# Hardware loops in place of batch passes written out, in a fused two-layer kernel on one core

## The chip, the cores and the metric

The kernel runs on one core of a Trainium2 chip. The metric is device time in microseconds, the median of several runs. A core has TensorE (PE, matmuls), VectorE (DVE), ScalarE (ACT), GpSimd (POOL) and SyncE (SP, which here only issues transfers). Each engine has a sequencer that reads the engine's own program; the engines meet in semaphores alone.

## The reference, cut to what matters

Two layers over `x` of 4 batches x 512 tokens x 512 channels, each an attention followed by a feed-forward part:

```python
x = x + L0_xattn(layernorm(x), ctx, ctx, ...)  # 16 heads, 4 KV heads, rotary, causal softmax, @ w_out.T
x = x + L0_ffn(layernorm(x), ...)              # silu(gate) * up, DFF 1376, LoRA of 8 experts, top 2
x = x + L1_xattn(layernorm(x), ctx, ...)       # kv = ctx @ W_k.T + b; softmax(layernorm(x kv kv^T))
x = x + L1_ffn(layernorm(x), ...)              # 64 experts, top 8, capacity 128, F 192
```

All four parts are in f32. The first three work batch by batch; the last one works expert by expert over the tokens of all batches.

## The kernel before

The program is written engine by engine, with every wait by hand. Part one walks over the four batches (`B = 4`); part two is the loop over 64 experts, from 1112.6 us on, which is untouched.

Part one is software-pipelined over batches. After the attention of batch 0, each engine makes three passes, `b` = 0, 1, 2. A pass holds the first layer's feed-forward part of batch `b`, the first layer's attention of batch `b + 1`, and, interleaved with that attention, the second layer's attention and router of batch `b` (the parts under `tail`). The feed-forward part of batch 3 and `last_tail` follow behind the passes. In the kernel before the passes are a Python `for`, so each engine's program holds them three times over, with `b` a number in each.

Within a pass:

- The feed-forward part works over 11 chunks of 128 hidden channels (`NF = 11`). Its chunk loop is already a hardware loop (`Fori`) on every engine: L1640 is PE's, L834 ACT's, L1294 DVE's, L612 POOL's and L472 SP's. DVE and POOL run the first round of theirs, `two_chunks(0)`, ahead of the loop with constants. A round on DVE also does `list_round` (lines 310 to 313: `MAX8` into `next8`, `MATCH_REPLACE8` on `KEYS`, a copy into `LST`) and `front_q`, the rotary step of the next batch (lines 921 to 933), whose operands are addressed by the counter.
- The attention goes over four groups of heads. PE transposes the probabilities `P` and the stacked keys and queries (L1426, L1435) into a ring of three PSUM banks; ACT and DVE copy them out in turn (L689, L1056), and the order is written out in `turning_order`. DVE takes the row maxima of the scores (L1047, into `NM`), ACT takes the exponentials (L676, into `P`). Before it reuses a bank, PE waits in `free` (through `wait_out`, L388) for the copy that empties it, beside its wait for `P`.
- At the end of the attention DVE adds the residual, normalises into `XN` (L1001), and runs `keys` (L1202). The next pass begins with PE transposing `XN` (L1585), ACT rounding it into `XTH` (L798), and DVE taking the rest into `XTL` (L1221), which PE multiplies by `acH` and `acL` (from L1366 on).

Of the kernel before, what the change touches and what calls it, by code (L numbers as in the profile page):

```python
# [25 lines left out]
B, T, C = 4, 512, 512  # L26
# [54 lines left out]
def build(nc, x, ctx_in, w, out, hx, acc):  # L81
# [328 lines left out]

    def ring(a):

        if a == 0:
            return Ring(ALONE, (4, 5, 7), 0, 0, 0, 0)
        return Ring(BESIDE, (7, 4, 5), a, len(ALONE) - len(BESIDE) + len(BESIDE) * a,
                    *(turned_by(ALONE, by) - turned_by(BESIDE, by) + turned_by(BESIDE, by) * a for by in "ad"))

    with nc.Block() as block:
        @block.sync
        def _(sp):  # L420
            def load_batch(b):
                ctx_rows, x_rows = ((ap[b * T:(b + 1) * T, :] if isinstance(b, int) else ap[bass.ds(b * T, T), :])
                                    for ap in (ctx_in, x))
                sp.dma_start(CTX[:, :, :], rows(ctx_rows, NT)).then_inc(S["ctx_loaded"], 16)
                sp.dma_start(XIN[:, :, :], rows(x_rows, NT)).then_inc(S["x_loaded"], 16)

            load_batch(0)
            for dst, src in ((cq, w["cos_q"]), (sq, w["sin_q"]), (ck, w["cos_k"]), (sk, w["sin_k"])):
                sp.dma_start(dst[:, :, :], src).then_inc(tables_loaded, 16)
            for dst, src, n in ((wq_bc, w["wq"], C), (wkn_bc, w["wkn"], CKV)):  # L430
                sp.dma_start(dst[:, :], bcast(src, n)).then_inc(tables_loaded, 16)
            for dst, src in CONSTANTS:
                sp.dma_start(dst[(slice(None),) * len(src.shape)], src).then_inc(setup_loaded, 16)
            sp.dma_start(bk_col[:, :], w["bk"].rearrange("(p a) -> p a", a=1)).then_inc(setup_loaded, 16)
            for dst, src, n in ((gam, w["gamma"], T), (bet, w["beta"], T), (ebias, w["ebias"], E0)):
                sp.dma_start(dst[:, :], bcast(src, n)).then_inc(setup_loaded, 16)

            sp.wait_ge(setup_dve, 1)
            sp.dma_start(hx[NTOK:ROWS, :], ZR[:, :]).then_inc(S["hx_stored"], 16)
            sp.dma_start(out[NTOK:ROWS, :], ZR[:, 0:C]).then_inc(S["out_stored"], 16)  # L440
            for t in range(ROWS // P):
                sp.dma_start(acc[t * P:(t + 1) * P, :], ZR[:, 0:C]).then_inc(acc_zeroed, 16)
            sp.wait_ge(acc_zeroed, 16 * (ROWS // P))
            alone(sp, "sp")

            def feed(b):

                last = b == B - 1
                sp.wait_ge(S["pv_ps"], 1 + G * (b + 1))
                alone(sp, "sp")  # L450
                sp.wait_ge(S["x1_ready"], 1 + NT * (b + 1))
                alone(sp, "sp")

                sp.dma_start(WRAW[0][:, :], w["ffn"][0:P, :]).then_inc(w_loaded[0], 16)
                sp.dma_start(WRAW[1][:, :], w["ffn"][P:2 * P, :]).then_inc(w_loaded[1], 16)
                if not last:
                    sp.wait_ge(S["ctxT_ps"], 1 + b + 1)
                    alone(sp, "sp")
                    load_batch(b + 1)
                sp.wait_ge(S["key_ready"], 1 + b)  # L460
                alone(sp, "sp")
                sp.dma_start(revt[:, :], w["revt"][:, cols(b, T)]).then_inc(S["rev_loaded"], 16)

                def load_w(f, slot):

                    sp.wait_ge(S["wg_hi"], 1 + b * NF + f - 1)
                    sp.wait_ge(S["wg_lo"], 1 + b * NF + f - 1)
                    sp.wait_ge(S["wd_hi"], 1 + b * NF + f - 1)
                    sp.wait_ge(S["wd_lo"], 1 + b * NF + f - 1)
                    alone(sp, "sp")  # L470
                    sp.dma_start(WRAW[slot][:, :], w["ffn"][span(f, P), :]).then_inc(w_loaded[slot], 16)
                with sp.Fori(1, NF // 2) as i:  # L472
                    load_w(2 * i, 0)
                    load_w(2 * i + 1, 1)
                load_w(NF - 1, 0)

                sp.wait_ge(S["x3_ready"], 1 + NT * (b + 1))
                alone(sp, "sp")
                sp.dma_start(rows(out[span(b, T), :], NT), X[:, :, :]).then_inc(S["out_stored"], 16)
                sp.wait_ge(S["gates_ready"], 1 + b + 1)  # L480
                alone(sp, "sp")
                sp.dma_start(rows(hx[span(b, T), :], NT), HN[:, :, :]).then_inc(S["hx_stored"], 16)
            for b in range(B - 1):
                feed(b)
            feed(B - 1)
            sp.wait_ge(S["hx_stored"], 16 * (B + 1))
            sp.wait_ge(S["out_stored"], 16 * (B + 1))

        @block.gpsimd
        def _(pool):  # L490
# [87 lines left out]
                                   ALU.subtract).then_inc(S["oT_lo"], 1)  # L578

            def ffn(b):  # L580
                last = b == B - 1

                def hidden(f, slot):
                    pool.wait_ge(S["hid_ready"], 1 + b * NF + f + 1)
# [40 lines left out]
            split_output(0, G - 2)  # L625
            power(0, 1)

            for b in range(B - 1):
                a, turns = b + 1, ring(b + 1)
                ffn(b)  # L630
                pool.wait_ge(S["wg_lo"], 1 + (b + 1) * NF)
# [25 lines left out]
        def _(act):  # L657
# [200 lines left out]
            first_group(0)  # L858
            attention(0, ring(0), None)
            keys_values(0)  # L860
            for b in range(B - 1):
                ffn(b)
                first_group(b + 1)
                attention(b + 1, ring(b + 1), b)
                softmax_exp(b)
                keys_values(b + 1)
# [6 lines left out]
        def _(dve):  # L873
# [340 lines left out]
                dve.wait_ge(S["xn_ready"], 1 + NT * (a + 1))  # L1214

            def ffn(b):
                last = b == B - 1
                for t in range(NT):
                    dve.wait_ge(S["xT_hi"], 1 + NT * b + t + 1)
                    sl = slice(t * P, (t + 1) * P)  # L1220
# [123 lines left out]
            after_attention(0)  # L1344
            step.end()
            step.per = DVE_B
            for b in range(B - 1):
                step.base, step.n = KSTEPS["dve_first"] + b * DVE_B, 0
                turns = ring(b + 1)
                ffn(b)  # L1350
                attention(b + 1, turns, b)
                dve.wait_ge(S["lgt_ps"], 1 + b + 1)
                gates(b, bank(1, 0, NT * E1).rearrange("p (t e) -> p t e", t=NT))
                after_attention(b + 1)
                keys(b, 1)
                step.end()
# [6 lines left out]
        def _(pe):  # L1363
# [25 lines left out]
            def first_group(fb):  # L1389

                for item, bk in enumerate(FIRST_STACKS):
                    pe.wait_ge(S["stack_ready"], 1 + 5 * G * fb + item + 1)
                    if bk == 4 and fb > 0:
                        pe.wait_ge(S["x2_ready"], 1 + NT * (fb - 1) + 1)
                    for t in range(NT):
                        mm = pe.transpose(bank(bk, t * P, (t + 1) * P), ([KS] + QS)[item][:, t, :], ident[:, :])
                    mm.then_inc(S["stack_T"], 1)
# [1 line left out]
                scores(fb * G, 0)  # L1399
                pe.wait_ge(S["stack_sb_a"], 1 + 5 * fb + 5)  # L1400
                scores(fb * G, 1)
                if fb > 0:
                    pe.wait_ge(S["x2_ready"], 1 + NT * fb)

            def attention(a, turns, b):
# [287 lines left out]
            pe.wait_ge(setup_loaded, SETUP_LOADED)  # L1693
            first_group(0)
            attention(0, ring(0), None)
            for b in range(B - 1):
                ffn(b)
                first_group(b + 1)
                attention(b + 1, ring(b + 1), b)
# [330 lines left out]
```

## Time and profile before

| | us |
|---|---|
| median of three runs | 1473.25 |
| lowest, highest | 1470.62, 1477.61 |
| the profiled execution | 1470.62 |
| its span | 1468.8 |
| mean granted TensorE clock | 0.926 of full speed |
| start of the passes' code (first `XN` transposition of `b` = 0) | 134.6 |
| the same of `b` = 1, 2 and of batch 3 behind the loop | 385.5, 636.3, 887.0 |
| first row transposition of the experts | 1112.6 |

### The profile page before, as it was taken

The numbers are of one execution on the slowest core, as the hardware profiler recorded it, in microseconds if no ns is written. First come the engines' busy times: TensorE is split into PE (matmuls) and PEld (weight loads), VectorE is DVE, ScalarE is ACT, GpSimd is POOL, SyncE is SP. The second block draws the span as 40 slices with busy tenths as digits, with TensorE's granted clock in tenths as the row PEclk, the third lists the DMA queues.
The fourth block names the chain that finished last, engine by engine and source line by source line (L and its number), as shares of the span: only waits on it lengthen the run. The fifth ranks groups of instructions, "written<-read, shape, count | busy, mean of one in ns | idle before, by whom it ended". The sixth has DMA issues, their size and how long they took to land. (4 is left out here: it accounts for less than half of the span.)

```text
span 1468.8 us, 19951 instructions
## 1 busy us (share of the span) xinstructions
PE 1222.6 (83%) x6297; PEld 897.2 (61%) x6297; DVE 827.1 (56%) x1677; ACT 498.5 (34%) x1137; POOL 488.2 (33%) x539
## 2 busy tenths in 40 slices
PE   0798999877899987889998788998406999999990
PEld 0566777656677765667786566776204666666660
DVE  7674777575687668477766856664582222222220
ACT  1582312564222166422127633221202333333230
POOL 3530222733032362302236231111004555555531
PEclk9998999998999998889999899999657999999995
DMA  7002221000332100042200003230078999999946
GB/s 253 1 1 92 79 102 54 0 1 30 124 105 78 52 1 1 30 145 84 103 27 0 1 37 113 98 104 0 29 310 264 354 354 357 354 347 355 288 65 129
DMA packets 44659, 180.77 MB, mean 123 GB/s; under 512 B 5356, under 2 KB 8428, under 8 KB 35764
## 3 DMA queue, kind: packets, MB, share of 16 engines
q1 hardware_dynamic: 29732, 140.15, 25.2%
q0 software_dynamic: 14864, 39.85, 11.9%
q8 instruction: 31, 0.51, 0.1%
q14 instruction: 32, 0.26, 0.1%
HBM read 149.28 MB, written 34.90 MB: 125 GB/s over the span
## 5 line engine op out<-in xcount | busy, mean ns | idle before, releaser
L1816 PE MATMUL PS<-WE,XGT 128*128 128x384 f32 x512 | 194.9, 504 | 1.5 <-DVE HM L1926 0.8
L676 ACT ACTIVATE P<-PS,NM 128x512 f32<-128x512 f32 (+3 forms) x256 | 132.3, 537 | 51.4 <-DVE NM L1047 50.6
L1366 PE MATMUL PS<-XTH,WHI 128*128 128x512 f32 x352 | 142.7, 405 | 1.0 <-ACT SIL L817 1.0
L1367 PE MATMUL PS<-XTL,WHI 128*128 128x512 f32 x352 | 140.9, 400 | 0.0
L805 ACT ACTIVATE WHI<-WRAW 128x1280 fp32r<-128x1280 f32 x44 | 56.1, 1274 | 248.8 <-DMA WRAW<-in_ffn 248.8
L1368 PE MATMUL PS<-XTH,WLO 128*128 128x512 f32 x352 | 140.2, 398 | 0.0
L590 POOL CAST HH<-HID 128x512 fp32r<-128x512 f32 x44 | 28.1, 639 | 317.9 <-DVE HID L1269 317.9
L1225 DVE TENSOR_TENSOR WLO<-WRAW,WHI 128x584 fp32r<-128x584 f32 (+1 forms) x88 | 110.7, 1258 | 30.4 <-ACT WHI L805 18.2
L1047 DVE TENSOR_REDUCE NM<-PS 128x2 f32<-128x1024 f32 (+2 forms) x96 | 98.7, 1042 | 49.6 <-PE PS L1375 49.1
L1426 PE MATMUL PS<-ident,P 128*128 128x128 f32 x640 | 105.2, 305 | 22.2 <-ACT P L676 12.8
L1816 PEld LDWEIGHTS PS<-WE,XGT 128*128 128x128 f32 x512 | 88.2, 192 | 57.9 <-issue 23.5
L1933 DVE COPY HMT<-PS 128x256 f32<-128x256 f32 x64 | 27.2, 425 | 163.9 <-PE PS L1825 163.9
L1426 PEld LDWEIGHTS PS<-ident,P 128*128 128x128 f32 x640 | 81.0, 158 | 34.4 <-ACT P L676 17.7
L560 POOL TENSOR_TENSOR sm<-sm,mhalf 128x4 f32<-128x4 f32 x16 | 16.3, 1018 | 219.2 <-DVE sm L979 219.2
L1385 PE MATMUL PS<-KST,QST 128*128 128x512 f32 (+3 forms) x256 | 69.5, 377 | 16.3 <-ACT P L676 15.7
L1760 POOL DMA_INDIRECT XG<-hx,IDX x64 | 64.5, 1008 | 51.2 <-POOL IDX L1757 44.5
L1366 PEld LDWEIGHTS PS<-XTH,WHI 128*128 128x128 f32 x352 | 67.4, 192 | 18.3 <-ACT SIL L817 3.0
L1368 PEld LDWEIGHTS PS<-XTH,WLO 128*128 128x128 f32 x352 | 67.8, 193 | 16.7
L1367 PEld LDWEIGHTS PS<-XTL,WHI 128*128 128x128 f32 x352 | 67.8, 193 | 15.3
L1056 DVE COPY PT<-PS 128x512 f32<-128x512 f32 (+1 forms) x96 | 61.4, 639 | 25.7 <-PE PS L1426 25.5
L1869 ACT ACTIVATE SL<-PS 128x192 f32<-128x192 f32 x64 | 21.2, 331 | 154.7 <-PE PS L1816 154.7
L1368 PE MATMUL PS<-WHI,HL 128*128 128x512 f32 x176 | 69.6, 395 | 0.0
(273 smaller groups left out, 2768.0 us busy)
## 6 DMA issues: line engine op xcount, KB each, us to landing
WE<-in_we SPq DMA_DIRECT2D x64, 1152.0 KB, 8.0
WRAW<-in_ffn SPq DMA_DIRECT2D x44, 932.0 KB, 4.6
hx<-HN SPq DMA_DIRECT2D x4, 1152.0 KB, 4.4
acc<-HN SPq DMA_DIRECT2D x17, 256.0 KB, 5.3
XIN<-in_x SPq DMA_DIRECT2D x4, 1024.0 KB, 10.3
out<-X SPq DMA_DIRECT2D x4, 1024.0 KB, 4.2
out<-acc POOLq DMA_DIRECT2D x1, 4096.0 KB, 23.2
CTX<-in_ctx SPq DMA_DIRECT2D x4, 256.0 KB, 7.0
```

What stands on the lines that cost most here:

```text
L676: act.activation(prob(t, n), PS[:, c0:c0 + (t + 1) * P], ACT.Exp, bias=NM[:, c:c + 1], accum_out=SSUM[:, c:c + 1]).then_inc(S["p_ready"], 1)
L805: act.activation(WHI[slot][:, 0:WD], WRAW[slot][:, 0:WD], ACT.Copy).then_inc(S["wg_hi"], 1)
L1047: dve.tensor_reduce(NM[:, t * HPG + n0:t * HPG + n0 + nh], src, AX, ALU.max, negate=True).then_inc(S["s_max"], 1)
L1056: dve.tensor_copy(prob_T(t, n0, nh), src).then_inc(S["ring_d"], 1)
L1225: sig(dve.tensor_tensor(WLO[slot][:, a:z], WRAW[slot][:, a:z], WHI[slot][:, a:z], ALU.subtract), lo, b * NF + n + 1)
L1366: pe.matmul(dst, a[0], b_[0], start=first, stop=False, **kw)
L1367: pe.matmul(dst, a[0], b_[1], start=False, stop=False, **kw)
L1368: return pe.matmul(dst, a[1], b_[0], start=False, stop=last, **kw)
L1385: pe.matmul(PS[:, a:a + n_keys], QST[n0 + n][:, t * P:(t + 1) * P], KST[:, 0:n_keys], start=(a % 512 == 0), stop=False, skip_group_check=True)
L1426: mm = pe.transpose(bank(bk, c, c + P), prob(t, n0 + n)[:, j * P:(j + 1) * P], ident[:, :])
L1760: pool.indirect_dma_start(out=XG[s][:, :], out_offset=None, in_=hx, in_offset=bass.IndirectOffsetOnAxis(ap=IDX1[s][:, 0:1], axis=0),).then ...
L1816: mm = pe.matmul(bank(2 + s % 2, 0, 2 * F1), XGT[s % 2][:, k, :], WE[s][:, k * 2 * F1:(k + 1) * 2 * F1], start=(k == 0), stop=(k == KC - 1))
```

## The change

The three passes become one body in a hardware loop, on all five engines: `with engine.Fori(0, B - 1) as b`. The tests that compared `b` with a number are rewritten so that they also work for a loop counter: inside the loop `last` is false, `ring(b + 1)` takes the form with the tail, and `first_group(b + 1)` keeps the waits that it had for every batch but the first. The order of work on each engine, the operations and their tiles are as they were. The inner `Fori` loops now lie within the outer one, and their thresholds depend on both counters.

```diff
--- before.py
+++ after.py
@@ -410,7 +410,7 @@
 
     def ring(a):
 
-        if a == 0:
+        if isinstance(a, int) and a == 0:
             return Ring(ALONE, (4, 5, 7), 0, 0, 0, 0)
         return Ring(BESIDE, (7, 4, 5), a, len(ALONE) - len(BESIDE) + len(BESIDE) * a,
                     *(turned_by(ALONE, by) - turned_by(BESIDE, by) + turned_by(BESIDE, by) * a for by in "ad"))
@@ -445,7 +445,7 @@
 
             def feed(b):
 
-                last = b == B - 1
+                last = isinstance(b, int) and b == B - 1
                 sp.wait_ge(S["pv_ps"], 1 + G * (b + 1))
                 alone(sp, "sp")
                 sp.wait_ge(S["x1_ready"], 1 + NT * (b + 1))
@@ -480,7 +480,7 @@
                 sp.wait_ge(S["gates_ready"], 1 + b + 1)
                 alone(sp, "sp")
                 sp.dma_start(rows(hx[span(b, T), :], NT), HN[:, :, :]).then_inc(S["hx_stored"], 16)
-            for b in range(B - 1):
+            with sp.Fori(0, B - 1) as b:
                 feed(b)
             feed(B - 1)
             sp.wait_ge(S["hx_stored"], 16 * (B + 1))
@@ -578,7 +578,7 @@
                                    ALU.subtract).then_inc(S["oT_lo"], 1)
 
             def ffn(b):
-                last = b == B - 1
+                last = isinstance(b, int) and b == B - 1
 
                 def hidden(f, slot):
                     pool.wait_ge(S["hid_ready"], 1 + b * NF + f + 1)
@@ -625,7 +625,7 @@
             split_output(0, G - 2)
             power(0, 1)
 
-            for b in range(B - 1):
+            with pool.Fori(0, B - 1) as b:
                 a, turns = b + 1, ring(b + 1)
                 ffn(b)
                 pool.wait_ge(S["wg_lo"], 1 + (b + 1) * NF)
@@ -858,7 +858,7 @@
             first_group(0)
             attention(0, ring(0), None)
             keys_values(0)
-            for b in range(B - 1):
+            with act.Fori(0, B - 1) as b:
                 ffn(b)
                 first_group(b + 1)
                 attention(b + 1, ring(b + 1), b)
@@ -1214,7 +1214,7 @@
                 dve.wait_ge(S["xn_ready"], 1 + NT * (a + 1))
 
             def ffn(b):
-                last = b == B - 1
+                last = isinstance(b, int) and b == B - 1
                 for t in range(NT):
                     dve.wait_ge(S["xT_hi"], 1 + NT * b + t + 1)
                     sl = slice(t * P, (t + 1) * P)
@@ -1344,7 +1344,7 @@
             after_attention(0)
             step.end()
             step.per = DVE_B
-            for b in range(B - 1):
+            with dve.Fori(0, B - 1) as b:
                 step.base, step.n = KSTEPS["dve_first"] + b * DVE_B, 0
                 turns = ring(b + 1)
                 ffn(b)
@@ -1390,7 +1390,7 @@
 
                 for item, bk in enumerate(FIRST_STACKS):
                     pe.wait_ge(S["stack_ready"], 1 + 5 * G * fb + item + 1)
-                    if bk == 4 and fb > 0:
+                    if bk == 4 and not isinstance(fb, int):
                         pe.wait_ge(S["x2_ready"], 1 + NT * (fb - 1) + 1)
                     for t in range(NT):
                         mm = pe.transpose(bank(bk, t * P, (t + 1) * P), ([KS] + QS)[item][:, t, :], ident[:, :])
@@ -1399,7 +1399,7 @@
                 scores(fb * G, 0)
                 pe.wait_ge(S["stack_sb_a"], 1 + 5 * fb + 5)
                 scores(fb * G, 1)
-                if fb > 0:
+                if not isinstance(fb, int):
                     pe.wait_ge(S["x2_ready"], 1 + NT * fb)
 
             def attention(a, turns, b):
@@ -1693,7 +1693,7 @@
             pe.wait_ge(setup_loaded, SETUP_LOADED)
             first_group(0)
             attention(0, ring(0), None)
-            for b in range(B - 1):
+            with pe.Fori(0, B - 1) as b:
                 ffn(b)
                 first_group(b + 1)
                 attention(b + 1, ring(b + 1), b)
```

## Rows read from the trace of the kernel before

**Rows 1.** The page: span and busy time of each engine
```profile
span 1468.8 us, 19951 instructions
...
PE 1222.6 (83%) x6297; PEld 897.2 (61%) x6297; DVE 827.1 (56%) x1677; ACT 498.5 (34%) x1137; POOL 488.2 (33%) x539
```

**Rows 2.** Busy time by stretch: us, each engine's busy (instructions), PE clock, DMA
```profile
636.30:887.00 250.70, 224.75 (x1222) 174.72 (x1222) 177.83 (x334) 98.95 (x236) 79.53 (x86) 0.94 0.16 57
887.00:1020.00 133.00, 131.03 (x588) 104.95 (x588) 76.45 (x139) 32.89 (x43) 20.95 (x22) 0.98 0.21 74
...
769.20:882.90 113.70, 93.45 (x637) 69.11 (x635) 77.00 (x143) 66.71 (x193) 42.47 (x48) 0.91 0.05 18
```

**Rows 3.** Sequencer instructions of single lines: count, duration ns min/median/max, first and last start
```profile
L1640 PEldq ALU_OP  x20: 32/32/32, 173.8 to 1009.1; - x20
L1640 PEldq COMPARE_BRANCH  x20: 76/208/226, 173.9 to 1009.2; - x20
...
L388 PEldq EVENT_SEMAPHORE  x267: 51/51/51, 55.9 to 867.3; - x134
```

**Rows 4.** Timeline of PE at an inner back edge
```profile
988.61 0.39 PE L1368 MATMUL PS<-LXH,WLO 72*128 72x512 f32 x1
988.84 0.40 PE L1366 MATMUL PS<-HH,WHI 128*72 128x512 f32 x1
```

**Rows 5.** Timeline of PE and DVE at a batch boundary
```profile
887.04 3.45 PE L1585 MATMUL PS<-ident,XN 128*128 128x128 f32 x16 [5.25 <-DVE XN L1001]
890.24 0.32 PE L1366 MATMUL PS<-acH,XTH 128*128 128x152 f32 x1
...
888.38 0.68 DVE L1202 TENSOR_TENSOR KEYS<-PS,revt 64x512 f32<-64x512 f32 x1
889.10 1.42 DVE L1221 TENSOR_TENSOR XTL<-PS,XTH 128x512 fp32r<-128x512 f32 x2
```

**Rows 6.** Timeline of DVE: same code with constants and with registers
```profile
431.00 0.69 DVE L921 TENSOR_TENSOR XN<-XN,cosw 128x512 f32<-128x512 f32 x1
431.73 0.42 DVE L922 TENSOR_TENSOR XN<-XN,sinw 128x256 f32<-128x256 f32 x1
...
452.13 0.69 DVE L921 TENSOR_TENSOR XN<-XN,cosw 128x512 f32<-128x512 f32 x1
452.95 0.43 DVE L922 TENSOR_TENSOR XN<-XN,sinw 128x256 f32<-128x256 f32 x1
...
919.16 0.82 DVE L310 MAX8 next<-KEYS 64x8 f32<-64x640 f32 x1
920.13 0.08 DVE L312 MATCH_VALUE_LOAD KEYS<-next,KEYS 64x8 f32 x1
...
940.17 0.82 DVE L310 MAX8 next<-KEYS 64x8 f32<-64x640 f32 x1
941.14 0.08 DVE L312 MATCH_VALUE_LOAD KEYS<-next,KEYS 64x8 f32 x1
```

**Rows 7.** Waits from 769 to 887 us: total us, times, longest
```profile
ACT P L676 <- DVE NM L1047: 14.5, 8, 3.6
DVE NM L1047 <- PE PS L1375: 11.7, 9, 4.7
```

**Rows 8.** DMA queues over one pass: packets, MB, share
```profile
q8 instruction: 7, 0.11, 0.2%
q14 instruction: 8, 0.07, 0.1%
```

**Rows 9.** DMA queues, first stretch of the expert loop
```profile
q8 instruction: 2, 0.03, 0.2%
```

**Rows 10.** DMA queues, from its first to its last back edge
```profile
q0 software_dynamic: 10725, 26.40, 46.9%
q14 instruction: 2, 0.02, 0.0%
```

**Rows 11.** DMA issues: KB, median us to landing
```profile
wkn_bc<-in_wkn SPq DMA_DIRECT2D x1, 64.0 KB, 4.3
```

## The prediction

> **What bounds the kernel now.** I read the page first. The profiled execution spans 1468.8 us, and TensorE (PE) is the busiest engine at 83%, VectorE (DVE) next at 56% [rows 1]. Then the busy time by stretch, cut at the first transposition of `XN` of each batch: one pass of the loop that the diff rewrites takes 250.7 us, and there are three, so 752 us of the run lie in rewritten code. In a pass PE is busy 224.75 us. The feed-forward part is PE's alone (131.0 of 133 us, seen in the last batch), and the attention part is shared: in 113.7 us PE is busy 93.5, DVE 77.0, ScalarE (ACT) 66.7 [rows 2]. The experts (from 1112.6 on) and what lies between batch 3 and them are not touched. So a cost in the loop reaches the end only if it lengthens PE's feed-forward work, the hand-overs of attention, or the batch boundary.
>
> **What the change does to the instruction streams.** All five engines now run the pass from a hardware loop. No matmul, activation, vector operation or data DMA is added or removed, and no tile moves: every compute address in the pass is static or already depends on the inner counter. 
>
> **(1) The branch.** The inner loops show it: on PE a counter update of 32 ns and a branch of 208 ns [rows 3]. At PE's inner back edge (around 988.2) the matmuls keep their pitch: 988.61 to 988.84 is 0.23 us, as in the middle of the body [rows 4]. So behind long matmuls PE's sequencer is ahead, and the branch is free. At the outer back edge PE stands idle anyway, 5.25 us until 887.04, waiting for `XN`; ACT, POOL and SP have nothing due there. Only DVE is exposed: it runs `keys` at 888.38 and the first `XTL` of the next pass at 889.10, and the branch lies between them [rows 5]. I take 0.2 us for it, PE's 208 ns rounded as the longest such row. PE starts on that `XTL` at 890.24, and `XTL` takes 0.71 us, so DVE has 0.4 us in hand there. The bare branch costs nothing.
>
> **(2) The register instructions.** DVE has the same code in both forms, because the first round of `two_chunks` is written out with constants and the later ones are in a loop. `front_q` with constants: an operation of 0.69 us from 431.00, the next at 431.73, so a gap of 0.04. In the loop: 452.13 plus 0.69, next at 452.95, a gap of 0.13. But those operations also compute a register for their address, after the wait. Where only the threshold is a register, as in `list_round`, 919.16 plus 0.82 to 920.13 and 940.17 plus 0.82 to 941.14 leave the same 0.15 [rows 6]. The threshold is computed while the operation before runs. The outer loop adds only this second kind; I price each at 0, and at 0.09 us if its cover is gone.
>
> The cover is thinnest on PE in attention. There I count from the code about 100 runs of matmuls per pass that need a threshold of their own. The register work comes between them, and most of them are 3 or 4 transpositions long. All exposed would be 100 x 0.09 = 9 us a pass, 27 us in all: the upper bound. There is a bound below nothing too. A PE instruction with two waits now needs an extra 51 ns semaphore instruction (`free`, L388, 267 of them, so 67 in a batch) [rows 3]. With registers the instruction that computes the second threshold can carry the first wait in its place. If every one of the 67 were late and gained 51 ns, that would be 3.4 us a pass, -10 us in all. Between these I go by what ends the waits. Among the engines of the ring these are ACT for DVE's maximum (14.5 us, 8 times) and DVE for PE's scores (11.7 us, 9 times) [rows 7]: engines standing still, under whose wait a register instruction is free. I take 0.5 us a pass, some six hand-overs of 0.09, so 1.5 us. In the feed-forward part the inner loops already work from registers; a second term in the expression adds instructions under matmuls of 0.23 us pitch, and I price it at 0.
>
> **(3) Code loading.** A pass pulls 7 packets of code on queue q8 [rows 8]. The straight program moves on, and so far no load shows as a pause. The first stretch of the expert loop loads 2 such packets [rows 9], and from its first back edge to its last none comes on q8 any more [rows 10]: a body of two or three packets stays on chip. Whether one of 7 stays no row shows. If it doesn't, the jump waits for a load. The lower bound is 0; the upper one is the shortest landing of a transfer that I have, 4.3 us for `wkn_bc` [rows 11]. I take 1.5 us, nearer to nothing because a code packet is small (0.11 MB in 7). Two jumps back are taken (three passes). On PE such a load lies under its 5.25 us of idleness, on the others under waits too; on DVE it is 1.5 + 0.2 - 0.4 = 1.3 us a jump, 2.6 us in all.
>
> The Trainium skill (Runtime: NRT & Kernel Launch, Instruction fetch mechanics) says that a taken branch to code outside the two buffered pages stalls for a load, and that this speaks for unrolling. By that rule every engine with a long body stalls at both jumps; this is the rival "code" below. The empty q8 column of the expert loop neither confirms nor denies it for the longer body.
>
> **Sum.** 3 x 0.5 + 2 x 1.3 = 4.1 us. The profiled execution itself took 1470.6 us (span 1468.8 plus 1.8 around it), which makes 1474.7. It was the fastest of the three runs shown; their median is 1473.25. I forecast the median: 1473.25 + 4.1 = 1477.4, taken as 1477. I call 0.5%, 7.4 us, what a measurement of this kernel can tell from no change.
>
> **Rivals.**
> *Sequencer-bound attention* (slower). The register work no longer fits between short runs of PE. For it: transpositions are short, and each run is ruled by two thresholds. Against it: PE's idle time in attention, 20 us a pass, and the 0.15 that stayed 0.15. From about 30 exposed instructions a pass it costs 8 us in all; all exposed, 27 us: 1500.
> *Code* (slower). Each jump waits the full 4.3 us on DVE, 4.1 after its slack, and PE, if its own load takes longer than its 5.25 us, joins in; twice that is 8 us, and with TensorE granted its lower level (1.2 GHz) longer after the longer pause, some 12: 1483 to 1486. For it: the body is more than twice the longest that was seen to stay.
> *No stall at all* (same). The body stays or is fetched ahead: 1.5 us, 1475. It differs from my forecast by the 2.6.
> *Merged waits* (faster, the other side). The 51 ns saved at late ring banks outweigh everything: it decides the sign once more than about 27 of the 67 a pass are late (27 x 0.051 x 3 = 4.1), and gives at most 1473 - 10 = 1463. Against it: PE waits for `P` as well as for banks, and then the change of order gives the time back.
>
> **Chances.** My forecast with its small stall 0.45, no stall 0.18 (both within 0.5%), sequencer-bound 0.13, code 0.15, merged waits 0.09. A half of the merged-waits case stays under 0.5%, and a seventh of the other two does. So: faster 0.05, same 0.71, slower 0.24. The range leaves out the far end of the sequencer case and the far end of merged waits: 1466 to 1489.
>
> **What would show it.** In the profile after: a pass near 251.2 us against 250.7; attention near 114.2 against 113.7; the feed-forward part at 133; the inner matmul pitch at 0.23. PE's idle time before L1585 stays near 5.3 us, and the gap between `keys` (L1202) and `XTL` (L1221) on DVE is 0.3 at entry and near 1.7 at the two jumps. The counts of code packets tell whether the body stayed. I am wrong if attention grows by more than 2 us a pass (register work on the path), if DVE or PE pauses over 3 us at a jump, or if the feed-forward part grows at all, since that would mean PE's sequencer is not ahead.

## The result: slower by 1.5%, outside the forecast range

| | before | after |
|---|---|---|
| median of six runs, us | 1470.87 | 1493.87 |
| lowest, highest | 1467.99, 1477.61 | 1492.49, 1497.31 |
| the profiled execution's span, us | 1468.8 | 1494.7 |

The ratio is 1.0154 with a 95% interval of 1.0131 to 1.0178. The forecast was 1477 (1466 to 1489). Of all executions of the kernel before, one, in the second set below, ran in a slow state (2068 us at a mean granted clock of 0.582) and is in no ratio.

The page of the changed kernel, against [rows 1]: nothing is gained or lost in what the engines compute (x6297 on PE, x1677 on DVE). The rise of PE's busy time from 1222.6 to 1235.2 us comes from the same number of matmuls.

```profile
span 1494.7 us, 21203 instructions
...
PE 1235.2 (83%) x6297; PEld 906.7 (61%) x6297; DVE 827.1 (55%) x1677; ACT 498.2 (33%) x1137; POOL 484.7 (32%) x539
```

The busy time by stretch, as in [rows 2]: the three passes, then the attention of the last pass, then the 133 us behind the last `XN`.

```profile
136.70:387.45 250.75, 224.86 (x1222) 174.42 (x1223) 177.06 (x333) 98.87 (x236) 78.40 (x86) 0.94 0.16 57
387.45:649.42 261.97, 229.08 (x1223) 177.99 (x1223) 177.56 (x334) 99.03 (x236) 78.39 (x86) 0.92 0.16 55
649.42:911.72 262.30, 231.23 (x1222) 180.25 (x1222) 177.81 (x334) 98.96 (x236) 78.37 (x86) 0.91 0.16 55
793.50:907.58 114.08, 93.97 (x634) 69.42 (x632) 76.50 (x142) 66.64 (x193) 42.26 (x47) 0.90 0.05 18
911.68:1044.68 133.00, 131.37 (x588) 105.61 (x588) 75.73 (x138) 32.87 (x43) 20.92 (x22) 0.97 0.21 74
```

This table nearly gives the answer. The first pass runs the same code as the others, with all its registers, but it is entered from above. It takes 250.75 us, where the kernel before took 250.94 for `b` = 0. The second and third are entered by a jump back, and take 11.2 and 11.6 us more than before (250.77 and 250.71). That is 22.8 us for two jumps, and the medians differ by 23.0. (The two profiled executions differ by 25.9 us. Of the rest, 2.1 us lie ahead of the first pass, which starts at 136.70 in place of 134.62, and 1.2 us behind the last. Neither stretch was changed, and the start of the first pass scatters from 131.2 to 136.8 us over the profiles of all runs here.)

Next, one jump. Timeline of DVE in the changed kernel at the second jump:

```profile
650.93 0.68 DVE L1202 TENSOR_TENSOR KEYS<-PS,revt 64x512 f32<-64x512 f32 x1 [0.20 <-DVE XN L1001]
657.48 2.32 DVE L1221 TENSOR_TENSOR XTL<-PS,XTH 128x512 fp32r<-128x512 f32 x3 [5.88 <-issue]
```

"issue" in the bracket means that DVE waited for nothing that the profile shows: neither a semaphore nor data. Before, `XTL` followed `keys` at once:

```profile
637.68 0.68 DVE L1202 TENSOR_TENSOR KEYS<-PS,revt 64x512 f32<-64x512 f32 x1
638.39 2.18 DVE L1221 TENSOR_TENSOR XTL<-PS,XTH 128x512 fp32r<-128x512 f32 x3
```

The sequencer's own instructions on the line of the loop say where the 5.88 us lie. In the window of this jump the branch starts at 651.7, and the next instruction that the sequencer gets hold of comes 5.6 us after its end, at 657.4:

```profile
L1347 DVEq COMPARE_BRANCH  x1: 63/63/63, 651.7 to 651.7; - x1
L1347 DVEq FUSED_REGOPS  x1: 70/70/70, 657.4 to 657.4; - x1
```

On PE the same shows in the branch itself; over the whole run, two of its three (the taken ones) last 3.7 and 3.8 us:

```profile
L1696 PEldq COMPARE_BRANCH  x3: 74/3690/3808, 379.5 to 903.8; - x3
```

PE's timeline after this jump, then the same places before:

```profile
649.42 3.67 PE L1585 MATMUL PS<-ident,XN 128*128 128x128 f32 x16 [5.32 <-DVE XN L1001]
658.23 0.50 PE L1366 MATMUL PS<-acH,XTH 128*128 128x152 f32 x1 [5.14 <-DVE XTL L1221]
...
668.55 0.71 PE L1366 MATMUL PS<-XTH,WHI 128*128 128x512 f32 x1
```
```profile
639.65 0.47 PE L1366 MATMUL PS<-acH,XTH 128*128 128x152 f32 x1
...
645.67 0.43 PE L1366 MATMUL PS<-XTH,WHI 128*128 128x512 f32 x1
```

PE's idle time ahead of `XN` is what it was (5.32 against 5.27): its own load lies under it. But it now stands still a second time, for 5.14 us, until DVE's `XTL`. Measured from the pass's first transposition, the first `acH` matmul starts 8.81 us later (3.32 before), and the first chunk matmul 19.13 us later (9.34 before). So 5.5 us are lost to the stall, and the 48 matmuls between these two rows take 10.3 us instead of 6.0: another 4.3 us. The granted clock tells why. Stretches of the changed kernel: `XN`'s transpositions, and the 11.3 us from the first `acH` matmul on.

```profile
649.42:652.90 3.48, 3.48 (x16) 3.27 (x16) 1.99 (x4) 1.79 (x3) 0.00 (x0) 0.50 0.99 383
658.10:669.40 11.30, 11.17 (x50) 11.07 (x51) 4.08 (x8) 0.20 (x1) 0.00 (x0) 0.50 0.00 1
```

Between these two stretches the clock had already been back: it is 1.00 from 653.5 to 656.0 us, 0.93 from 656 to 657, and 0.50 again from 657.0 on, while PE stands still. So the matmuls begin at a clock that fell a second time, during the pause.

In the kernel before, the clock was 0.50 over `XN`'s transpositions too, and back at 0.97 in the stretch behind them:

```profile
636.33:639.80 3.47, 3.47 (x17) 3.47 (x18) 3.37 (x6) 1.79 (x3) 0.00 (x0) 0.50 0.98 377
640.30:651.30 11.00, 11.00 (x72) 9.90 (x72) 6.53 (x28) 1.69 (x3) 0.00 (x0) 0.97 0.25 92
```

A clock of 0.50 is TensorE's lower level, 1.2 GHz. Of the third pass's 11.6 us, 5.5 are thus the pause and 4.3 the lower clock in these 48 matmuls; of the other 1.8, 0.9 lie in the first five matmuls behind them, which still run at the lower clock (2.12 us against 1.19), and I haven't resolved the rest.

### The profile page after: what moved, and what is told of

Read it like the earlier page. It is cut to its first block and busy times, and to the rows that moved or that the text cites. A ratio compares the mean times of both kernels' runs of the same rounds, so it can differ in the third digit from the quotient of the medians.

```text
span 1494.7 us, 21203 instructions
## 1 busy us (share of the span) xinstructions
PE 1235.2 (83%) x6297; PEld 906.7 (61%) x6297; DVE 827.1 (55%) x1677; ACT 498.2 (33%) x1137; POOL 484.7 (32%) x539
## 3 DMA queue, kind: packets, MB, share of 16 engines
q0 software_dynamic: 14864, 39.85, 11.9%
## 5 line engine op out<-in xcount | busy, mean ns | idle before, releaser
L1426 PE MATMUL PS<-ident,P 128*128 128x128 f32 x640 | 103.1, 302 | 21.4 <-DVE PT L1056 11.2
## 6 DMA issues: line engine op xcount, KB each, us to landing
XIN<-in_x SPq DMA_DIRECT2D x4, 1024.0 KB, 10.3
```

Source lines behind the costliest of these rows:

```text
L1426: mm = pe.transpose(bank(bk, c, c + P), prob(t, n0 + n)[:, j * P:(j + 1) * P], ident[:, :])
```

## The experiments

All ratios are against the kernel before, run on the same chip at the same time (medians of it: 1471.26, 1471.77 and 1470.33 us in the three sets). A ratio is estimated from all executions of a pair, so it can differ from the quotient of two medians; where that matters, both are given.

**One engine at a time.** First everything but DVE as loops, then DVE alone.

```diff
 # dve_flat: the changed kernel with
-            with dve.Fori(0, B - 1) as b:
+            for b in range(B - 1):
 # dve_rolled: the kernel before with
-            for b in range(B - 1):
+            with dve.Fori(0, B - 1) as b:
```

> The changed kernel, with the pass loop of DVE alone written out three times again; the other four engines keep their hardware loop. Theory (DVE's stall behind its jump back sets everything; what PE, ACT, POOL and SP lose at theirs lies under waits): the time goes back to that of the kernel before, 1471 to 1474 us, a ratio of 1.000 +- 0.002, and all three passes take 250.7 to 251 us. Rival A (any engine's jump or the registers cost as much): it stays above 1485 us. Rival B (the others' stalls are hidden by DVE's today and come out once it is gone; PE's own stall of 3.7 us is near its idle time of 5.3 us): some 2 us a jump, 1475 to 1478 us.

> The kernel before, with the pass loop of DVE alone as a hardware loop; the other four engines are written out. Theory (DVE's stall sets everything): as slow as the whole change, 1491 to 1497 us, a ratio of 1.014 to 1.017, and passes two and three take 262 us each against 250.8 for the first; DVE pauses 5.6 us between the end of its keys and its first XTL. Rival (the engines' code loads get in each other's way, since all five jump within 2 us of each other, and the pause of DVE is long only for that): the pause shrinks to some 2 us and the time is 1475 to 1480 us.

Measured: dve_flat 1474.43 us, ratio 1.0032 (1.0008 to 1.0055); dve_rolled 1495.14 us, ratio 1.0157 (1.0140 to 1.0174). The third pass of dve_flat, then that of dve_rolled and its DVE at the first jump:

```profile
636.69:887.37 250.68, 225.23 (x1222) 175.00 (x1223) 177.90 (x334) 98.83 (x236) 80.89 (x86) 0.94 0.16 58
```
```profile
650.35:913.16 262.81, 231.06 (x1222) 180.33 (x1223) 177.74 (x334) 98.69 (x236) 78.23 (x86) 0.92 0.15 55
```
```profile
395.73 2.32 DVE L1221 TENSOR_TENSOR XTL<-PS,XTH 128x512 fp32r<-128x512 f32 x3 [5.89 <-issue]
```

DVE's loop alone costs all that the change costs, and its pause is just as long when no other engine jumps. The interval of dve_flat leaves out 1.0, although its passes are as before. Three of its nine executions took 1479.5 to 1484.3 us at a mean granted clock of 0.920 to 0.922, the other six 1472.5 to 1475.6 us at 0.925 to 0.928, and what set the three apart wasn't profiled. So a rest of 0.1 to 0.5% for the other four engines isn't excluded by this run. The one with the rotated loop, below, has these four loops as well, and its interval leaves room for 0.3% at most.

**Is the second half of the cost TensorE's clock?** One kernel keeps PE busy while DVE stalls, the other pauses DVE without any outer loop.

```diff
 # dve_rolled_pe_busy: dve_rolled with, behind PE's XN transpositions,
+                if b in (1, 2):
+                    for _ in range(50):
+                        pe.transpose(bank(3, 384, 512), ident[:, :], ident[:, :])
 # delay_long (46) and delay_short (12): the kernel before with, ahead of DVE's first XTL,
+                if b in (1, 2):
+                    for k in range(46):
+                        dve.memset(next8[:, :], 0.0).then_inc(S["pause"], 1)
+                        dve.wait_ge(S["pause"], 1 + (b - 1) * 46 + k + 1)
```

> The run with DVE's loop alone, plus 50 filler transpositions of the identity on PE, at batches 1 and 2, between its XN transpositions and its wait for XTL; they write PSUM columns that nothing reads. They fill PE's wait for DVE. Theory (of the 11.3 us a jump, 5.6 are DVE's pause and the rest is TensorE at its lower granted clock afterwards): the pause stays at 5.6 us, the clock part goes, passes two and three take 256 to 258 us, and the whole 1482 to 1485 us. Rival (the rest is not the clock but work of DVE or ACT that is late): passes two and three stay at 262 us, the whole at 1491 to 1497 us.

> The kernel before, without any outer loop, with 46 memsets of eight columns on DVE, each waiting for the one before, ahead of the first XTL of batches 1 and 2: a pause of DVE of about 5.8 us that has nothing to do with code. Theory (the jump costs what any such pause at that place costs): each pause costs about 11 us, passes two and three take 262 us, the whole 1490 to 1497 us. Rival (the loop costs something besides, such as slower code supply for the rest of the pass): each pause costs 5.4 to 6 us (the pause less 0.4 us of slack), and the whole is 1482 to 1485 us.

Measured: dve_rolled_pe_busy 1486.8 us, ratio 1.0129 (1.0090 to 1.0168), four times from 1480.7 to 1496.5; delay_long 1496.95 us, ratio 1.0177 (1.0160 to 1.0194). Of the first, its profiled execution (1480.73 us): passes two and three, and the clock behind the `XN` transpositions of the third.

```profile
384.02:641.58 257.56, 231.65 (x1273) 181.11 (x1273) 177.75 (x334) 98.97 (x236) 78.30 (x86) 0.94 0.16 56
641.58:897.29 255.71, 229.52 (x1272) 179.31 (x1272) 177.75 (x334) 98.86 (x236) 78.30 (x86) 0.95 0.16 56
...
645.00:651.00 6.00, 6.00 (x55) 5.82 (x54) 1.35 (x2) 1.68 (x3) 0.00 (x0) 1.00 0.57 199
651.00:660.00 9.00, 9.00 (x63) 8.21 (x63) 6.19 (x28) 0.20 (x1) 0.00 (x0) 1.00 0.00 1
```

DVE's pause is still 5.8 us, but the clock is at 1.00 and the third pass costs 5.0 us instead of 12.1 (262.81 in dve_rolled), and the second 6.8 instead of 11.9: about the pause alone. So the mechanism stands in the passes that I can see. But the median of the four runs lies 6 us above the profiled one, outside the 1482 to 1485 us that I expected, and where the others lost time stays open, since only this one was profiled. Of delay_long, its DVE at the second pause, and the clock behind it:

```profile
648.19 5.69 DVE L1220 MEMSET next<- 64x8 f32 x46
```
```profile
653.00:666.00 13.00, 11.34 (x51) 11.15 (x52) 5.32 (x16) 0.20 (x1) 0.00 (x0) 0.50 0.01 5
```

Passes two and three take 262.4 and 261.6 us (first `XN` transpositions at 383.73, 646.10 and 907.69). A pause of the same length with no outer loop costs the same 11 to 12 us, so nothing else about the loop is needed to explain its passes. The median lies 3 us above that of the changed kernel. In the profiled execution the unpaused boundary of batch 3 also costs 5.7 us, which would more than make that up (587.5 us from its first `XN` transposition to the end of the span; in the kernel before 1468.8 - 887.04 = 581.8 [rows 1, 5]).

> The kernel before, with 12 chained memsets instead of 46 on DVE ahead of the first XTL of batches 1 and 2: a pause of 1.5 us, the size of the load that the prediction assumed. Theory (such a pause costs its length less the slack of 0.4 us and leaves TensorE's clock alone): 1.1 us each, 1473 to 1475 us, a ratio of 1.0015. Rival (a pause at this place costs about twice its length whatever it is, as 5.7 us cost 12): 3 us each, 1477 to 1478 us, a ratio of 1.004.

Measured: 1485.7 us, ratio 1.0061 (1.0031 to 1.0091), and in two groups: four of ten times lie at 1473.9 to 1475.0 us, six at 1485.3 to 1490.6. By the median both expectations miss, though the four fall where the theory put them. (The quotient of the medians is 1.0095; with two groups of executions neither figure describes a typical one.) The profiled execution (1486.79 us) has a pause of either kind. The two pauses, and the clock from 1.8 us after the first began and from 3.5 us after the second; the last row is the stretch behind the `XN` transpositions of batch 3, where nothing pauses DVE:

```profile
389.24 1.44 DVE L1220 MEMSET next<- 64x8 f32 x12
...
641.48 1.44 DVE L1220 MEMSET next<- 64x8 f32 x12
```
```profile
391.00:395.00 4.00, 3.54 (x32) 3.54 (x32) 3.86 (x5) 1.61 (x2) 0.00 (x0) 0.96 0.81 278
...
645.00:649.00 4.00, 4.00 (x21) 4.00 (x21) 2.36 (x4) 0.00 (x0) 0.00 (x0) 0.50 0.26 91
900.95:912.45 11.50, 11.50 (x53) 11.21 (x53) 3.69 (x7) 1.96 (x3) 0.00 (x0) 0.50 0.03 10
```

With the clock back at 0.96 the pass took 252.2 us; with the clock at 0.50 it took 258.1. The same 1.44 us pause costs 1.5 or 7.4 us, although PE waits 0.64 us for `XTL` behind either. And the boundary of batch 3 stayed low too, without a pause of its own; it did so in delay_long as well, but not in the kernel before. So the clock can be late to come back at a boundary, which costs about 6 us; it doesn't take a long pause for that, nor any pause of DVE, as batch 3 shows. Behind the long pauses it was low each time in the profiles of the changed kernel, dve_rolled and delay_long. The 1.5 us load that the prediction assumed could have met a late clock as well. The kernel before has such executions too: in the second set 6 of its 28 took 1476.6 to 1483.6 us at a mean granted clock of 0.917 to 0.922, the others 1468.2 to 1474.1 us at 0.924 to 0.929. That these six had one late return each is likely and not shown, since none of them was profiled. What decides it at a single boundary stays open.

**Hide the stall.** DVE's loop is rotated: its jump back moves into the attention, where DVE waits for PE.

```diff
-            with dve.Fori(0, B - 1) as b:
-                ffn(b); attention(b + 1, ring(b + 1), b); ...
+            middle = first_half(0)                 # up to the last group's normalising
+            with dve.Fori(0, B - 2) as b:
+                second_half(b, middle)
+                first_half(b + 1)
+            second_half(B - 2, middle)
```

> All five engines keep their hardware loop, but DVE's is rotated: its jump back lies in the middle of the attention, ahead of the last group's normalising, where DVE waits some 9 us for PE. DVE then makes two rounds with one jump back; the order of its work is unchanged. Theory (what a jump costs depends on what hides it, and a code load of 5.6 us fits under 9 us of waiting): the time goes back to that of the kernel before, 1470 to 1475 us, and the passes take 250.7 to 251 us. Rival A (the load begins only once PE's result has come, since the sequencer stops at the wait ahead of the jump): one jump costs its 5.6 us in the attention, 1477 to 1482 us. Rival B (registers and branches cost, not the place): it stays above 1485 us.

Measured: 1472.82 us, ratio 1.0012 (0.9992 to 1.0031): no measurable difference from the kernel before. The sequencer at the jump, then DVE's timeline there:

```profile
L1365 DVEq COMPARE_BRANCH  x1: 63/63/63, 611.1 to 611.1; - x1
L1365 DVEq FUSED_REGOPS  x1: 88/88/88, 613.9 to 613.9; - x1
```
```profile
611.01 0.69 DVE L1056 COPY PT<-PS 128x512 f32<-128x512 f32 x1 [2.74 <-PE PS L1438]
620.94 0.69 DVE L1080 TENSOR_TENSOR OT<-PS,UN 128x512 f32<-128x512 f32 x1 [9.24 <-PE PS L1468]
```

The load still happens, and takes 2.8 us; it ends at 613.9, and DVE has nothing to do until 620.94. All five engines are loops here, so registers, branches and the other four loads are measured together. They cost nothing that shows: the three passes of the profiled execution add up to 752.8 us against 752.4 (251.0, 251.3 and 250.4 us), and the interval of the ratio ends at 0.3%. But why 2.8 us here and 5.6 at the batch boundary? The two places differ in what the DMA engines do. First dve_rotated while its load lasts, then the changed kernel during its second pause (the last two figures are the DMA engines' busy share and GB/s):

```profile
611.10:613.90 2.80, 2.14 (x32) 0.94 (x32) 0.60 (x1) 0.00 (x0) 0.00 (x0) 1.00 0.01 3
```
```profile
651.70:657.40 5.70, 1.39 (x7) 0.99 (x5) 0.00 (x0) 2.67 (x4) 0.00 (x0) 0.80 0.83 286
```

**The load by itself.** Two programs measure it, without the kernel around it.

```python
for n in sizes:
    with engine.Fori(0, 3) as r:          # on PE in the second program: 2 rounds
        for i in range(n):
            one(i).then_inc(s, 1)         # a memset of 128x1, a copy of it, or a transposition
        engine.wait_ge(s, 1 + r * n + (k + n - 1))
```

> A program that computes nothing of the reference and writes zeros: on DVE, ACT, POOL and PE in turn, one engine at a time, a hardware loop of three rounds around a body of n equal small operations (n = 96, 160, 256, 384, 512 and 768 on DVE; the first five on ACT and POOL; 64, 128, 256, 512 and 768 transpositions on PE, two instructions each). Read is the gap between the last operation of a round and the first of the next. Theory (a body that doesn't fit into what the engine keeps must be fetched again at the jump): up to 160 or 256 instructions the gap stays under 0.5 us, and above it is 3.5 to 6 us, about the same for every longer body. Rival (the stall grows with the body, or exists only where data transfers or the other engines' loads stand in the way): the gap is under 1 us for all sizes, or it grows with n.

> Again a program that computes nothing of the reference and writes zeros: loops of three rounds around n small operations, first on DVE alone (n = 256, 384, 512), then on DVE (the same) and ACT (256, 384) while SyncE keeps transfers of 512 KB from DRAM to SBUF under way, and at the end on PE two rounds each of 1024, 1280 and 1536 transpositions without transfers. The jumps of the program without transfers cost 3.0 us on DVE and 2.5 us on ACT, those of the changed kernel 5.6 and 4.2 us in the middle of the batch's transfers. Theory (a code load shares the DMA engines with the data and queues behind it): with transfers the gap of 384 and 512 instructions grows from 3.0 to 5 us or more on DVE and from 2.6 to 4 us or more on ACT; that of 256 stays at 0.5 us. Rival (the kernel's longer gap comes from where its body lies in the code, so that the jump needs two loads): 3.0 and 2.6 us as without transfers. PE: no gap up to 768 transpositions so far; if it keeps a body by its size too, a gap of 2 us or more appears at one of the three sizes.

Measured on DVE without transfers, at the first jump of each loop: first n = 256, then 384 with its second pause, 512 and 768 (the number in the bracket is the gap).

```profile
43.52 1.02 DVE L53 MEMSET V<- 128x1 f32 x35 [0.53 <-DVE V L53]
...
66.29 1.25 DVE L53 MEMSET V<- 128x1 f32 x43 [3.03 <-issue]
68.62 0.42 DVE L53 MEMSET V<- 128x1 f32 x14 [1.09 <-issue]
...
114.00 1.10 DVE L53 MEMSET V<- 128x1 f32 x38 [2.97 <-issue]
...
178.34 0.96 DVE L53 MEMSET V<- 128x1 f32 x33 [3.24 <-issue]
```

Up to 256 operations the gap is 0.5 us; from 384 on it is 3.0 to 3.2 us, whatever the length, with another 1.1 to 1.6 us some 40 operations later. From there on a gap of 0.3 us follows every 128 operations, so this second pause is probably the wait for the next packet of code, which no run shows by itself. ACT and POOL have the same bound: no gap over 0.5 us at 256, and 2.6 and 2.9 us at 384. DVE again, with transfers of 380 GB/s: n = 256, then 384, and the load of that stretch.

```profile
145.18 0.88 DVE L59 MEMSET V<- 128x1 f32 x30 [0.53 <-DVE V L59]
...
173.17 1.08 DVE L59 MEMSET V<- 128x1 f32 x37 [6.25 <-issue]
177.98 2.06 DVE L59 MEMSET V<- 128x1 f32 x72 [3.73 <-issue]
```
```profile
160.00:240.00 80.00, 0.00 (x0) 0.00 (x0) 41.99 (x1477) 0.00 (x0) 0.00 (x0) 1.00 0.99 382
```

With the DMA engines full the same jump costs 6.2 us. At the kernel's boundary they are nearly full (383 GB/s at its start, 286 over the pause), and its 5.6 us lie near the loaded figure and far from the quiet one. The traces also show what grows. At four jumps (the first at n = 384 in either program, that of dve_rotated, the first of dve_rolled) the code packet ahead of DVE's restart moves in 0.3 us, and DVE resumes 1.4 to 1.6 us after it has moved. But the packet starts 1.0 us after the branch in the quiet program and in dve_rotated, 3.6 us after it in dve_rolled, and 4.1 us after it in the program with transfers. So it is the wait before the packet moves that grows. Whether the place of the jump in the code adds something wasn't tried. ACT's long body came after the transfers had ended, so its row under traffic is missing. PE, without transfers, at 768 transpositions (first program) and 1024 (second):

```profile
1212.57 1.61 PE L71 MATMUL PS<-ident 128*128 128x128 f32 x13 [0.56 <-PE PS L71]
```
```profile
599.22 2.15 PE L73 MATMUL PS<-ident 128*128 128x128 f32 x9 [3.64 <-issue]
```

PE keeps a body of 768 weight loads and matmuls, and loads again at 1024. Its packets come on q8, those of DVE on q14. From 600 to 713 us, while PE alone repeats its loop of 1024, and from 66 to 81 us, while DVE alone repeats that of 384:

```profile
q8 instruction: 9, 0.15, 0.5%
```
```profile
q14 instruction: 5, 0.04, 0.9%
```

**A version faster than both.** If idle time ahead of a boundary lowers the clock, then so does the 5.25 us that the kernel before already had [rows 5].

```diff
             def ffn(b):
+                for _ in range(44):
+                    pe.transpose(bank(7, 0, P), ident[:, :], ident[:, :])
                 for t in range(NT):
                     pe.wait_ge(S["xn_ready"], 1 + NT * b + t + 1)
```

> The kernel before, plus 44 filler transpositions of the identity on PE ahead of the wait for the first XN of every batch, into a PSUM bank that is free there. They fill PE's idle 5.25 us at the batch boundary. Theory (the 3.6 us of the XN transpositions run at 0.5 to 0.6 of the clock only because of that idle time): these take 1.8 us instead of 3.3 at each of four boundaries, the matmuls behind them gain a little, and the time falls by 4 to 7 us to 1464 to 1467 us. Rival (the clock is lowered there for another reason, or lowered later for the added work): no change within 0.2%, 1469 to 1474 us, or slower. In the run with 50 fillers behind the XN transpositions the times of four executions lay between 1480.7 and 1496.5 us, which speaks for the rival.

> All five engines keep their hardware loop, DVE's rotated as in the run before, and PE's idle time ahead of XN is filled with the 44 transpositions. Theory (the two effects add: the rotated loop is worth nothing against the kernel before, the fillers 0.3%): 1466 to 1471 us, a ratio of 0.995 to 0.999. Rival (PE's own code load of 3.7 us, which lay under the idle time, now comes on top of the fillers and delays XN's transpositions by up to 3.7 us at each of two jumps): 1472 to 1477 us, a ratio of 1.001 to 1.004.

Measured: pe_warm 1468.79 us, ratio 0.9966 (0.9946 to 0.9987); rotated_warm 1470.8 us, ratio 0.9999 (0.9981 to 1.0017). PE of pe_warm at the first boundary:

```profile
380.00 4.97 PE L1583 MATMUL PS<-ident 128*128 128x128 f32 x44
385.68 2.02 PE L1587 MATMUL PS<-ident,XN 128*128 128x128 f32 x16 [0.72 <-DVE XN L1001]
388.49 0.34 PE L1366 MATMUL PS<-acH,XTH 128*128 128x152 f32 x1 [0.79 <-DVE XTL L1221]
```

The 16 transpositions take 2.02 us where they took 3.31 at this boundary in the kernel before (3.31 to 3.67 over all four). Yet the first `acH` matmul comes 2.81 us behind the first of them, where it came 3.06 us behind before: most of the gain turns into a wait for `XTL`. By the ratio 0.34% is left, some 5 us and within the 4 to 7 that I expected; by the medians it is 3.0 us. This profile can't settle it, since its execution (1471.63 us) is the second slowest of twelve, and its passes gain 1.1 us in all. None of the twelve lies above 1472.7 us, while 6 of 28 executions of the kernel before do, by some 4 us or more; that the fillers make late returns of the clock rarer would fit, and isn't shown. With the rotated loop on top no gain shows. In its profile the passes take 251.3 and 252.5 us where PE's jump is taken and 250.1 where it isn't, as if PE's own load were coming out from under the fillers; one profile of runs that spread over 6 us doesn't settle that.

## Why the prediction was wrong

- **What bounds the kernel, and where a cost can reach the end:** held. The cost came out at the batch boundary, on DVE, between `keys` and `XTL`, the one place that the prediction called exposed. PE's load lay under its idle 5.3 us, ACT's under its 6.3 us wait for `XN`'s transpositions (its first `XTH` came no later), as argued.
- **(1) The branch at 0:** held. The instruction lasts 63 ns on DVE; what follows it belongs to (3).
- **(2) Registers, 1.5 us:** nothing that can be told from 0. The first pass took 250.75 us against 250.94, and the rotated loop has all registers at a ratio of 1.0012. Attention in the third pass took 114.08 us against 113.7 [rows 2], which looks like the forecast 0.5; but measured from PE's first transposition of the stacked keys to its last of `MK`, attention scatters by 1 us over the three passes of the kernel before (112.0, 113.0 and 112.0 us), and in the changed one it is 111.9, 111.3 and 112.9. The stretch of 133 us lies behind the loop and says nothing of its registers. The semaphore instructions on PE's L388 fell from 267 [rows 3] to 93, so waits were merged as the rival *merged waits* had it; that gained nothing either.
- **(3) Code loading, 1.3 us a jump: the step that failed.** The load on DVE was put at 1.5 us, "nearer to nothing because a code packet is small", with 4.3 us as the upper bound. It is 5.6 us. The size of the packet isn't what it costs: 8 KB moved in 0.3 us whether the DMA engines were quiet or full, while the jump took 2.8 to 3.2 us with quiet DMA engines and 6.2 us with full ones. And it falls at the worst place, where the boundary moves up to 380 GB/s. The upper bound was a landing of a single transfer near the start (`wkn_bc`, [rows 11]), taken without asking what the DMA engines are doing at the jump. `revt`, issued at this very boundary, took 6.9 us in the changed kernel and 6.2 us before. That was the nearest row.
- **The same step, what is late next:** a pause of 5.6 us on DVE was costed as its length less the slack. PE stands still for it, its clock falls again meanwhile, and it then runs at 0.50 for more than 11 us. That doubled the bill, to 11.2 and 11.6 us a jump. The rival *code* had the mechanism, this consequence too, and 0.15 of the chances, but priced both jumps at "some 12" where they cost 22.8. Its clock term was never worked out, although the rows for it were at hand: in the kernel before the 5.25 us of idleness are followed by 3.5 us at 0.50.
- **The evidence on residence was misread.** The argument that "a body of two or three packets stays on chip" while no row shows whether one of 7 does counted packets on q8. The two programs show that q8 follows PE and q14 DVE. So [rows 8 to 10] spoke of PE on q8, and DVE's own body was to be looked for on q14: 8 packets a pass of some 8 KB each (0.07 MB in 8). How many of the 8 were DVE's and how many ACT's and POOL's these rows don't tell, so they could not have settled it either.

The Trainium skill (Runtime: NRT & Kernel Launch, Instruction fetch mechanics) says that a taken branch outside the buffered code stalls for a fetch, and that an engine buffers two pages of 256 instructions, PE 2048 instructions in all. The trace agrees with the stall. It agrees for PE (1536 instructions stay, 2048 and the loop's own do not). For DVE, ACT and POOL the bound is lower: 256 operations stay and 384 don't, though 384 are fewer than two pages hold, and here the measurement decides. With this rule as the main case and its stall priced at the boundary's DMA load, the forecast would have been slower.

## What to carry to other kernels

Before a long body is rolled into a hardware loop, count each engine's instructions in it: over some 256 on DVE, ACT or POOL, or between 1536 and 2048 on PE, every jump back costs a code load: on DVE 3 us in quiet and 6 us while the DMA engines are full, in quiet 2.6 to 2.9 us on ACT and POOL and 3.6 us on PE. Put the back edge of each engine where that engine waits anyway, away from bulk transfers; the loop then costs little or nothing, as the rotated one did (0.12%, within its noise). And price a pause that TensorE has to sit out with the matmuls that follow it at its lower clock, not by its length alone.

## What the runs showed that I had not expected

- The clock's answer to a pause isn't in proportion to it. 1.44 us of delay cost 1.5 us in one pass and 7.4 us in the next pass of the same execution, since the clock came back soon behind one and late behind the other; ten executions fell into two groups some 10 us apart.
- DVE pauses for about 0.3 us at every 128th operation of a long body without a jump (0.32 to 0.35 us each in the first program), and for some 1.3 us each with the DMA engines full. So straight code isn't free of fetch costs there either, where operations are as short as 0.03 us. ACT and POOL show no such pauses in quiet (ACT none at all within a body, POOL one of 0.7 to 0.9 us behind each load).
- Filling TensorE's idle time with transpositions of an identity made the kernel faster by 0.34% (0.13 to 0.54%; by the medians 0.2%), with 176 more matmuls in it.
